# A decoder layer: zero rows stored in the attention, the first expert's weights loaded in three pieces, five unread products on TensorE

**Trace summary.** How to read it: one execution, slowest core, us unless ns; L and a number is a source line. 1 busy time by engine, 2 the same in 40 slices (tenths; PEclk the granted TensorE clock), 3 DMA queues, 4 the chain that set the end, 5 groups by cost and what they waited for, 6 DMA issues and landing times. The chain is left out here.

```text
span 1549.2 us, 27140 instructions
## 1 busy us (share of the span) xinstructions
PE 1439.1 (93%) x7546; PEld 1024.9 (66%) x7546; DVE 953.0 (62%) x1426; ACT 730.3 (47%) x1416; POOL 867.5 (56%) x706
## 2 busy tenths in 40 slices
PE   6999999789999999999949999999999999999990
PEld 5878888534444444443537888888888888888870
DVE  2334333777888878888945555555555555656554
ACT  4212221278777787776333444434344443444233
POOL 4435332554677658645646636656666666476222
PEclk9999999989999999999759999999999999999995
DMA  5201003455575585661175546656666566473326
GB/s 202 84 22 51 14 26 59 80 93 70 92 145 110 95 151 110 95 112 48 55 254 141 147 94 170 168 119 167 160 160 162 153 164 166 115 199 81 64 58 231
DMA packets 94926, 181.37 MB, mean 117 GB/s; under 512 B 19240, under 2 KB 22056, under 8 KB 94152
## 3 DMA queue, kind: packets, MB, share of 16 engines
q1 hardware_dynamic: 75096, 133.04, 34.2%
q0 software_dynamic: 18544, 46.13, 15.1%
q10 hardware_dynamic: 1152, 0.52, 0.2%
HBM read 116.32 MB, written 33.73 MB: 97 GB/s over the span
## 5 line engine op out<-in xcount | busy, mean ns | idle before, releaser
L948 DVE TENSOR_REDUCE stage<-ps_a 128x2 f32<-128x1024 f32 x256 | 300.2, 1217 | 71.5 <-PE ps_a L1297 70.5
L746 ACT ACTIVATE probs<-ps_b 128x512 f32<-128x512 f32 x504 | 274.3, 596 | 49.8 <-PE ps_b L1312 46.7
L2082 POOL TENSOR_TENSOR we_split<-we_raw,we_split 128x512 f32 (+1 forms) x192 | 248.7, 1535 | 80.7 <-ACT we_split L2073 78.8
L2404 PE MATMUL ps_y<-we_split,hT 128*128 x912 | 231.5, 402 | 2.7 <-DVE hT L2326 2.7
L2404 PE MATMUL ps_u<-we_split,xT 128*128 x912 | 230.9, 402 | 0.0
L2404 PE MATMUL ps_g<-we_split,xT 128*128 x912 | 226.9, 397 | 0.5 <-POOL we_split L2082 0.5
L2404 PEld LDWEIGHTS ps_g<-we_split,xT 128*128 128x128 f32 x912 | 171.9, 189 | 42.8 <-issue 0.9
L2404 PEld LDWEIGHTS ps_y<-we_split,hT 128*128 128x128 f32 x912 | 165.5, 188 | 37.9 <-issue 3.1
L2404 PEld LDWEIGHTS ps_u<-we_split,xT 128*128 128x128 f32 x912 | 166.2, 189 | 34.1
L2246 ACT ACTIVATE hT<-ps_h 128x512 fp32r<-128x512 f32 x76 | 45.3, 596 | 303.7 <-PE ps_h L2376 268.9
L2194 POOL DMA_INDIRECT scratch_acc<-x_keep,to_rows x76 | 121.2, 1595 | 112.5 <-issue 52.2
(11 more groups left out here) (345 smaller groups left out, 2210.8 us busy)
## 6 DMA issues: line engine op xcount, KB each, us to landing
we_raw<-in_w_expert SPq DMA_DIRECT2D x192, 256.0 KB
stack<-xT_raw SPq DMA_DIRECT2D x192, 128.0 KB, 5.6
we_bias<-in_b_expert SPq DMA_DIRECT2D x16, 768.0 KB, 4.5
stage<-in_w SPq DMA_DIRECT2D x5, 1024.0 KB, 5.4
xT_raw<-in_xT SPq DMA_DIRECT2D x4, 1024.0 KB, 6.9
x_tok<-in_x POOLq DMA_DIRECT2D x16, 256.0 KB, 3.0
acc_sb<-scratch_acc SPq DMA_DIRECT2D x8, 512.0 KB, 7.8
out<-res_sb SPq DMA_DIRECT2D x8, 512.0 KB, 4.6
```

Source lines behind the costliest of these rows:

```text
L746: nc.scalar.activation(probs[:, n % 3, h], src[:], ACT.Exp, scale=DH ** -0.5).then_inc(b_kept, 1)
L948: nc.vector.tensor_reduce(out[:, :, i, k % NC], ps_a[i][:], AX.X, ALU.max, negate=True).then_inc(a_kept[i], 1)
L2082: nc.gpsimd.tensor_tensor(lo, W["raw"][:, k, c], hi, ALU.subtract).then_inc(W["lo"], 1)
L2404: mm = nc.tensor.matmul(out[:], left[:, a, c], w[:, bass.ds(par, 1), k, b, c].squeeze(1), start=(n == 0), stop=(n == len(passes) - 1))
```

**Starting point.**

| what | before |
|---|---|
| time, median of 3 runs | 1552.27 us (1546.77 to 1552.8) |
| the profiled execution's own time | 1550.83 us |
| its span in the profile | 1549.2 us |
| TensorE matmul (PE) busy | 1439.1 us, 93% of the span |
| GpSimd (POOL) / VectorE (DVE) / ScalarE (ACT) busy | 867.5 / 953.0 / 730.3 us |
| bytes moved by DMA | 181.37 MB |
| route's first instruction to the experts' first | about 775.6 to 794.6 us |
| 780 to 790 us: PE busy, DMA share, granted PE clock | 3.51 of 10 us, 1.01, 0.50 |
| 790 to 800 us: the same | 0.46 of 10 us, 0.45, 0.50 |
| 800 to 810 us: the same | 8.02 of 10 us, 0.76, 0.67 |
| 820 to 880 us: PE busy, granted PE clock | all of it, 1.00 |

**Task.**

```python
x = _layernorm(x + _L0_attn_ref(x, Wq, Wk, Wv, Wu, Wo))        # linear attention, 16 heads
x = _layernorm(x + _L0_xattn_ref(x, ctx, mask, mask, ...))     # cross attention with softmax
x = _layernorm(x + _L0_ffn_ref(x, ...))                        # 16 experts, 4 chosen for each token
# _L0_ffn_ref:
logits = x @ router_weight.T + router_bias
top_val, top_idx = jax.lax.top_k(logits, 4); top_val = softmax(top_val)
gate, up = (x @ gate_up_proj[e] + bias)[..., ::2], [..., 1::2]  # clipped at 7
out = sum over the chosen e of score_e * (((up + 1) * gate * sigmoid(1.702 * gate)) @ down_proj[e] + bias_e)
```

**Change tried.** The zeros are no longer stored in the route: GpSimd clears a part of `R["weights"]` at the attention's begin, and SyncE stores the zeros from there in the attention, after its three mask loads. In the route, SyncE loads the first expert's weights in three pieces of 1 MB instead of twelve of 256 KB, and puts the store of the late tiles' weights behind the first piece; it ends the block by waiting for the late weights' and the rows' stores alone. TensorE makes one product of the identity and a token tile at the end of the route, and four before the first `turn_x` of the experts, behind the wait for biases and identity; nothing reads their results.

```diff
@@ -446,6 +446,9 @@
             sp.wait_ge(o_gated, NT)
             for b in range(1, 4):
                 load_mask(b)
+            sp.wait_ge(half_set, 3)
+            sp.wait_ge(R["loaded"], 80)
+            store_zeros(sp, S, R)
 
             for b in range(B - 1):
                 if b >= 1:
@@ -566,6 +569,7 @@
 
             nc.gpsimd.memset(minus_half[:], -0.5).then_inc(half_set, 1)
             nc.gpsimd.memset(minus_half2[:], -0.5).then_inc(half_set, 1)
+            nc.gpsimd.memset(R["weights"][:, 0:P + 2 * KC], 0.0).then_inc(half_set, 1)
             pool.wait_ge(half_set, 2)
             pool.wait_ge(half_set, 1)
 
@@ -641,7 +645,7 @@
             gate(NT - 1, 3)
             pool.wait_ge(proj_made, 3 * NT)
             nc.gpsimd.memset(v_aug, 1.0).then_inc(half_set, 1)
-            pool.wait_ge(half_set, 3)
+            pool.wait_ge(half_set, 4)
             fill_v(0, 0)
             token_rstd(NT - 2)
             fill_v(0, 1)
@@ -1161,7 +1165,7 @@
                     invert(b - 1)
                 if b == B - 2 and s == 7:
                     dve.wait_ge(b_made, USE["qk", B - 1, 3, 1] + 1)
-                    dve.wait_ge(R["loaded"], 80)
+                    dve.wait_ge(R["loaded"], 112)
                     dve.wait_ge(b_kept, USE["logits", 1] + 1)
                     top_experts(nc, dve, R, K, Z, 0)
                 if b == B - 2 and s == 9:
@@ -1646,6 +1650,15 @@
     }
 
 
+def store_zeros(sp, S, R):
+
+
+    for name, width in (("x2", D + 2 * E_), ("acc", D)):
+        sp.dma_start(S[name][TOK:TOK + P, :].rearrange("p (c d) -> p c d", c=KC),
+                     R["weights"][:, 0:width // KC].unsqueeze(1).to_broadcast([P, KC, width // KC])).then_inc(
+                         R["loaded"], 16)
+
+
 def load_router(sp, A, R):
     for dst, src in (("w", A["router_w"]), ("b", A["router_b"].to_broadcast([P, E_])), ("before", A["before"]),
                      ("iota_p", A["iota_p"]), ("iota_f", A["iota_f"])):
@@ -1878,12 +1891,12 @@
         R["weights_made"], 1)
 
 
-def store_weights(sp, S, R, K, part):
+def store_weights(engine, S, R, K, part):
 
     first, tiles = (0, EARLY_TILES) if part == 0 else GROUPS_OF[LATE]
-    sp.wait_ge(R["weights_made"], part + 1)
+    engine.wait_ge(R["weights_made"], part + 1)
     rows = S["x2"][first * P:(first + tiles) * P, D:D + 2 * E_]
-    sp.dma_start(rows.rearrange("(t p) e -> p t e", p=P), shaped(K["weights"], tiles, 2 * E_)).then_inc(
+    engine.dma_start(rows.rearrange("(t p) e -> p t e", p=P), shaped(K["weights"], tiles, 2 * E_)).then_inc(
         R["weights_stored"], 16)
 
 
@@ -1930,37 +1943,29 @@
         unset = sb("unset", [P, PLACES])
         expert_s = sb("expert_s", [1, TILES])
         new_f = sb("new_f", [1, TILES])
-        zero = sb("zero3", [P, P + 8])
 
         ps_r = ctx.enter_context(nc.psum_tensor("ps_r", [P, D], F32))
         ps_n = ctx.enter_context(nc.psum_tensor("ps_n", [P, D], F32))
 
-        set_ = sem("set3")
         rank_made = sem("rank_made")
-        dummy_stored = sem("dummy_stored")
 
         block = ctx.enter_context(nc.Block())
 
         @block.sync
         def _(sp):
-            load_weights(sp, A, W, 0)
+            for k in range(3):
+                sp.dma_start(W["raw"][:, k], A["w_expert"][0][:, k]).then_inc(W["loaded"][k], 16)
+                if k == 0:
+                    store_weights(sp, S, R, K, 1)
             load_biases(sp, A, W, 0, 0)
             load_biases(sp, A, W, 1, 1)
             sp.dma_start(W["ident"][:], A["ident"]).then_inc(W["small_loaded"][1], 16)
-            sp.wait_ge(set_, 1)
-            sp.dma_start(S["x2"][TOK:TOK + P, :].rearrange("p (c d) -> p c d", c=KC),
-                         zero[:].unsqueeze(1).to_broadcast([P, KC, P + 8])).then_inc(dummy_stored, 16)
-            sp.dma_start(S["acc"][TOK:TOK + P, :].rearrange("p (c d) -> p c d", c=KC),
-                         zero[:, 0:P].unsqueeze(1).to_broadcast([P, KC, P])).then_inc(dummy_stored, 16)
-            store_weights(sp, S, R, K, 1)
-            sp.wait_ge(dummy_stored, 32)
             sp.wait_ge(R["x2_stored"], 16 * (B + 1))
             sp.wait_ge(R["acc_stored"], 16 * (B + 1))
             sp.wait_ge(R["weights_stored"], 32)
 
         @block.gpsimd
         def _(pool):
-            nc.gpsimd.memset(zero[:], 0.0).then_inc(set_, 1)
             pool.wait_ge(R["slots_made"], LATE + 1)
             split_lo(nc, pool, W, 0, 0, 0, range(KC))
 
@@ -2034,6 +2039,8 @@
             for t in late_tiles:
                 spread_tile(nc, pe, R, table, t, in_tile[:, t - EARLY_TILES], of_tile[:, t - EARLY_TILES])
 
+            nc.tensor.matmul(ps_m[:], ident[:], x[:, 0, :], start=True, stop=True)
+
 
 def weight_buffers(nc, ctx):
 
@@ -2057,8 +2064,7 @@
 
     for k in range(3):
         for c in range(KC):
-            if e > 0:
-                sp.wait_ge(W["lo"], 3 * KC * (e - 1) + KC * k + c + 1)
+            sp.wait_ge(W["lo"], 3 * KC * (e - 1) + KC * k + c + 1)
             sp.dma_start(W["raw"][:, k, c], A["w_expert"][e][:, k, c]).then_inc(W["loaded"][k], 16)
 
 
@@ -2069,7 +2075,7 @@
 def split_hi(nc, act, W, e, slot, k):
 
     dst = W["split"][:, bass.ds(slot, 1), k, 0].squeeze(1)
-    act.wait_ge(W["loaded"][k], 16 * KC * e + 16 * KC)
+    act.wait_ge(W["loaded"][k], 16 * KC * e + 16)
     nc.scalar.activation(dst, W["raw"][:, k], ACT.Copy).then_inc(W["hi"], 1)
 
 
@@ -2415,6 +2421,8 @@
 
             pe.wait_ge(W["small_loaded"][0], 16)
             pe.wait_ge(W["small_loaded"][1], 32)
+            for t in range(NT - 4, NT):
+                nc.tensor.matmul(ps_h[:], ident[:], x[:, t, :], start=True, stop=True)
             turn_x(0, 0)
             turn_x(1, 1)
             read_expert(0)
```

**Forecast.** Bound taken: the end of the route's block, then table read, gather, turn and first products. Block 4 us less 1.5 leaves 2.5, plus 2.4 from the clock, about 5 at best, taken as 4.5: 1547.8 us, 8 in 10 within 1542.5 to 1552.5.

**After the run.** The edit hardly moved the run time (-0.22%).

The changed kernel took 1548.12 us (median of 19 runs, 1543.26 to 1552.38) against 1550.83 us for the kernel before on the same chips (19 runs, 1546.77 to 1555.88). The ratio is 0.9978 with a 95% interval of 0.9968 to 0.9987: about 3.4 us less, between 2.0 and 5.0 (the two medians alone lie 2.7 us apart).

The account below looks back on a forecast made before the run.

Parts of the forecast that it names:

- The block was held by small stores at the end of SyncE's queue, not by ScalarE: Route's end: the late weights' store landed last, at 794.1 us; without the zeros and issued early, the block ends 4 us sooner.
- The weight loads were limited by bandwidth: Route: the second and third weight pieces wait for the late weights, yet ScalarE's last split stays near 790 us.
- The four products hold the first turn back by 1.5 us: Experts' begin: waiting for the biases, they start near 792 us, take 1.1 to 1.3 us each, take back 1.5 us.
- The raised clock gives 2.4 us back: Experts' begin, TensorE: 1.4 us from the first 12 products and about 0.5 us from each of two turns.
- the products add 0.9 us net: Experts' begin: the four unread products take back 1.5 us by delaying the first turn and give 2.4 us through the clock.
- Behind the passage the gain stays: After the passage from route to experts, TensorE is busy throughout, so the whole gain, taken as 4.5 us, remains.
- The zeros' stores in the attention cost nothing: Attention: the moved stores of zeros are small, 0.5 MB, and were priced at nothing.

**Why the prediction was right in size, and where its steps missed.**

The main cause of the measured gain is that the route's block ends 4.5 us sooner: from SyncE's first weight load to the experts' first instruction it takes 14.50 instead of 18.98 us. Two parts of the change are needed for that together, the zeros moved out of the route and the weights loaded in three pieces. With the zeros stored in the route again it took 19.07 us and the time was that of before (ratio 1.0001, 0.9989 to 1.0013). With the weights loaded in twelve pieces again it took 16.63 us (0.9997, 0.9981 to 1.0013). The zeros moved alone gave 16.50 us (0.9993, 0.9982 to 1.0003). The block ends with the last of several things: the zeros' landing, the late weights' landing, ScalarE's last split. Whoever takes away one meets the next.

Point by point:

- **The block was held by small stores at the end of SyncE's queue, not by ScalarE: right.** Before, the late weights' store took 9.2 us to land, 4.23 us of them its own issue; behind the first piece it took 1.9 us, and the block ends with ScalarE's last split. The Trainium skill ("DMA: Bandwidth & Descriptors", section "Queues, rings and completion order") says that on each DMA engine a queue's descriptors are consumed in ring order; the trace agrees, as the same 32 KB store took 1.9 us early in the queue and 10.7 us when it stood behind all weights, biases and the identity. The prediction was 4 us, measured were 4.5. It counted the store's early place among the causes; with the store last again the block ended only 0.9 us later (one trace), and two traces with the same queue differ by 1.0 us.
- **The weight loads were limited by bandwidth, so holding two of three pieces back for the late weights would leave ScalarE's last split near 790 us: the split did end there, but by two errors that cancel.** From the first load to the end of that split it took 14.6 us before and 14.2 us in the changed kernel. With three pieces that are not held back it took 12.8 us, so waiting for the late weights cost 1.5 us. With twelve that are not held back it took 13.7 to 14.6 us in three traces, so the larger pieces gave back 1 to 2 us; with twelve held back it took 16.4 us. While SyncE waited, the transfers ran dry: from 780 to 784 us the DMA engines were busy 0.67 of the time, against 0.98 before. And the bandwidth itself depended on the pieces: with the engines as busy (0.98 and 0.99), 256 KB pieces moved 305 GB/s and 1 MB pieces 412 GB/s.
- **The four products hold the first turn back by 1.5 us: too small.** They waited for the identity, not for the biases, and started near 792 us as foreseen, but took 5.52 us, not 4.4 to 5.2: at the low clock the two records of each came 0.85 us apart, 1.7 us a product, where the step took the price of a turn, which has as many columns. With the products left out, the first turn started 2.43 us sooner. 0.3 us of the miss lie in the products; the other 0.6 us are the gather, which landed that much sooner than foreseen. The Trainium skill ("FP8 and Floating Point Precision", section "TensorE Precision Notes") counts 4 passes through the array for a true fp32 product; the trace agrees, as a rounded product of the same 512 columns took 0.42 us at the low clock (12 in 5.08 us), a quarter of 1.7.
- **The raised clock gives 2.4 us back: right in sum, by luck.** From the first turn to the up products it took 6.58 us with the products. Without them it took 8.40 us in the kernel before, 9.07 us in the changed kernel without the products, and 9.41 us with only the zeros moved, as the clock rose at different places within the first 12 products (4.40, 5.08 and 5.42 us). So the products gave 1.8 us against the kernel before, and 2.5 us within the changed one. The second turn's 0.5 us brought nothing: the first gate product starts 1.6 us after it at either clock.
- **So the products add 0.9 us net: the traces show nothing of it.** Without them the up products come 28.34 us after the first load against 28.28 us; the times (ratio 0.998, 0.997 to 0.9991, against 0.9978) are too coarse for 0.9 us. Given to the kernel before alone they gained 2.7 us up to that point, 1.0 us of it in a block that ended sooner in that trace, and lost more behind it: the second expert's weights start only after the first gathers, ScalarE waited for them, TensorE idled 2.36 us, and at the low clock the next 12 products took 5.48 instead of 3.06 us (time 1.0008, 0.9995 to 1.0021).
- **Behind the passage the gain stays: right for the whole change.** From the second tile's down products to those of the 71st it takes 639.9 us in all eight traces. What comes after that scatters: to the end of the span it takes 721.0 us before, 721.5 us after, and up to 723.4 us in the others.
- **The zeros' stores in the attention cost nothing: nothing speaks against it.** The first weight load came at 773.6 to 778.5 us with them and at 775.6 to 778.2 us without, a scatter in which a small cost would not show.

Forecast were 4 us for the block, less 1.5 for the delay, plus 2.4 from the clock, taken as 4.5. Measured against the kernel before are 4.5, less 2.2, plus 1.8: 4.1 us in the trace, and 3.4 us (2.0 to 5.0) in time. The block gave a little more and the products less, so the sum came out close. That the forecast time, 1547.8 us, lies only 0.3 us from the measured median is luck besides: it was counted from 1552.27 us, and the kernel before took 1550.83 us beside the changed one.

**What to carry to other kernels.**

Where a block waits for its stores, list everything that it waits for with its landing time, last first: removing the last is worth only the distance to the next, and parts that bring nothing measurable alone can bring the whole together. A small store lands sooner ahead of the large loads (1.9 instead of 10.7 us here), but if its data come late it holds up every load behind it (1.5 us here), so what its place is worth depends on which of the two ends the block. Large loads in few pieces keep the issuing engine for less time (1.6 instead of 6.2 us here), and here they moved more bytes in the same busy time (412 against 305 GB/s). Work put in to raise the clock has to fit into time in which the engine waits anyway, and what it speeds up must not run into the next load.

**What the runs showed that was not expected.**

An issue of 256 KB keeps SyncE for about 0.5 us (12 in 6.31 us). With twelve such pieces the block ended 2 us later than with three, although the DMA engines were busy most of the time; how the 2 us divide between the issues and the lower rate of the small pieces is not shown. The issue of the late weights' 32 KB store kept SyncE for 4.23 and 3.22 us in the two kernels where it stood right behind the zeros' stores, and for 0.37 to 0.43 us in all others; the cause stays open. And a wait of TensorE of 2.36 us, just after a stretch at full clock, was followed by a clock at the low level and 12 products of 5.48 us; waits of 1.1 to 1.75 us at the same place in the other kernels were not.
